# Three quarters' measured products copied by ScalarE and combined after the last superposition; squares by tile; first loads in pieces; one spread moved

## The diff under test

The measured products of quarters 0 to 2 are each copied from PSUM to SBUF by ScalarE (three copies of 128x512 a quarter) and VectorE combines them from there, in a step of its own ("combine"), which the list places behind the last superposition; the last quarter is done as before. The square of a unit's values is made in two halves, one for each tile ("half" and "n2"), instead of one of 128x2048. The forms and the norm of a quarter stand earlier in the list, and the steps of the last quarter, the posts and the outputs in another order. The first loads come in pieces: two for x (whose layout in memory is regrouped), two for w1, two for the first slot of w2r, with wv between them. One of the spreads of probabilities is done inside the third score step, instead of in the qk step that follows.

```diff
--- before.py
+++ after.py
@@ -117,25 +117,24 @@
         else:
             steps += [("wo",)]
         steps += [t[0]]
-        if bt:
-            steps += [("form", bt - 1, 0)]
         if bt < BT - 1:
             steps += [("split", bt + 1, 0)]
-        steps += [t[1], ("n2", u)]
+        steps += [("half", u), t[1], ("n2", u)]
         if bt:
-            steps += [("supT", u - 1)]
+            steps += [("form", bt - 1, 0), ("norm", bt - 1), ("supT", u - 1)]
         steps += [("unit", u)]
         if bt < BT - 1:
             steps += [("split", bt + 1, 1)]
         if bt:
-            steps += [("form", bt - 1, 1), ("norm", bt - 1)]
-        steps += [t[2], ("cosines", u), t[3], ("n2", u + 1), ("super", u), ("moments", u), ("unit", u + 1)]
+            steps += [("form", bt - 1, 1)]
+        steps += [t[2], ("cosines", u), ("half", u + 1), t[3], ("n2", u + 1), ("super", u), ("moments", u), ("unit", u + 1)]
     last = BT - 1
-    steps += [("meas", 0), ("evac", 0), ("cosines", u + 1), ("meas", 1), ("supT", u), ("evac", 1), ("square", 0), ("form", last, 0),
-              ("super", u + 1), ("meas", 2), ("supT", u + 1), ("form", last, 1), ("amp", 0), ("evac", 2), ("square", 1), ("amp", 1),
-              ("meas", last), ("square", 2), ("amp", 2), ("moments", u + 1), ("norm", last), ("evac", last), ("square", last)]
-    steps += [("post", 0), ("pos", 0), ("amp", last), ("post", 1), ("pos", 1), ("norml", 0), ("out", 0), ("norml", 1), ("out", 1)]
-    return steps + [("post", 2), ("pos", 2), ("norml", 2), ("post", 3), ("pos", 3), ("out", 2), ("norml", 3), ("out", 3)]
+    steps += [("meas", 0), ("evac", 0), ("meas", 1), ("evac", 1), ("supT", u), ("cosines", u + 1), ("meas", 2), ("evac", 2), ("super", u + 1),
+              ("supT", u + 1), ("combine", 0), ("form", last, 0), ("form", last, 1), ("combine", 1), ("square", 0), ("square", 1), ("amp", 0),
+              ("combine", 2), ("amp", 1), ("square", 2), ("meas", last), ("moments", u + 1), ("norm", last), ("amp", 2)]
+    steps += [("evac", last), ("post", 0), ("pos", 0), ("square", last), ("post", 1), ("norml", 0), ("amp", last), ("pos", 1), ("out", 0), ("post", 2),
+              ("norml", 1), ("pos", 2), ("norml", 2)]
+    return steps + [("post", last), ("out", 1), ("out", 2), ("pos", last), ("norml", last), ("out", last)]
 
 
 def tiles_of(step):
@@ -172,6 +171,8 @@
                 for h in range(HALVES) for gh in range(2) for x in range(2)]
     if s == "attn":
         return [(("attn", *a, et, r), "ai_ready" if r else "ar_ready", 1) for et in range(KD) for r in range(2)]
+    if s == "meas" and a[0] < BT - 1:
+        return [((s, *a, q), "meas_read", 1) for q in range(3)]
     if s == "inter" or s == "meas":
         return [((s, *a, 0), "i_ready", 1), ((s, *a, 1), "r_ready", 1), ((s, *a, 2), "common_ready", 1)]
     if s == "supT":
@@ -238,7 +239,7 @@
 
     common_at = {}
     for st in steps:
-        if st[0] in ("inter", "evac"):
+        if st[0] == "inter" or st == ("evac", BT - 1):
             common_at[st] = len(common_at)
 
     with ExitStack() as ctx:
@@ -274,7 +275,7 @@
         rnorm = sb("rnorm", [P, BT])
 
 
-        xs = R1[:, 8192:9216].rearrange("p (k b) -> p k b", k=KH)
+        xs = R1[:, 8192:9216].rearrange("p (u k b) -> p u k b", u=BT, k=KH)
         w1s = R1[:, 9216:10240].rearrange("p (e k o) -> p e k o", e=2, k=KH)
         b1s = R1[:, 10240:10752]
         hs = R1[:, 10752:12800].rearrange("p (u f) -> p u f", u=BT)
@@ -453,8 +454,14 @@
             return range(2 * ec, 2 * ec + 2)
 
         def measured(eng, bt):
-            eng.wait_ge(sem("r_ready"), common_at[("evac", bt)] + 1)
-            eng.wait_ge(sem("i_ready"), common_at[("evac", bt)] + 1)
+            if bt < BT - 1:
+                eng.wait_ge(sem("mri_ready"), 2 * (bt + 1))
+            else:
+                eng.wait_ge(sem("r_ready"), common_at[("evac", bt)] + 1)
+                eng.wait_ge(sem("i_ready"), common_at[("evac", bt)] + 1)
+
+
+        raw_m = [R1[:, 1536 * bt:1536 * (bt + 1)].rearrange("p (q f) -> p q f", q=3) for bt in range(BT - 1)]
 
         def values_out(eng):
             for j in range(STAGES):
@@ -474,13 +481,13 @@
         def _(sp):
             src = {"W2": lambda e, np_: (w2r, w2i)[e][:, np_, :], "Wt": lambda t, e: (wk, wq, wv)[t][e], "Wo": lambda i: wo[:, i, :]}
 
-            def first_loads(count):
-                for n, ld in enumerate(loads[:count]):
-                    sp.dma_start(slot(ld), src[ld[0]](*ld[1:])).then_inc(sem(f"slot{n % SLOTS}"), 16)
-
-            sp.dma_start(w1s, w1).then_inc(sem("in_enc"), 16)
+            for e in range(2):
+                sp.dma_start(w1s[:, e], w1[:, e]).then_inc(sem(f"in_enc{e}"), 16)
+
+            sp.dma_start(slot(loads[0])[:, 0:1024], w2r[:, 0, 0:1024]).then_inc(sem("in_first"), 16)
             sp.dma_start(b1s, rows[0:1, 0:512].to_broadcast([P, 512])).then_inc(sem("in_b1"), 16)
-            first_loads(2)
+            sp.dma_start(slot(loads[1]), src["Wt"](*loads[1][1:])).then_inc(sem("slot1"), 16)
+            sp.dma_start(slot(loads[0])[:, 1024:2048], w2r[:, 0, 1024:2048]).then_inc(sem("slot0"), 16)
             sp.dma_start(col[:], cols).then_inc(sem("in_const"), 16)
             sp.dma_start(idn[:], ident).then_inc(sem("in_const"), 16)
             sp.dma_start(b2c[:], b2).then_inc(sem("in_const"), 16)
@@ -596,13 +603,13 @@
             for st in steps:
                 s, a = st[0], st[1:]
                 if s == "enc":
-                    pe.wait_ge(sem("in_enc"), 16)
-                    pe.wait_ge(sem("in_x"), 16)
                     for b in range(BT):
                         key = ("enc", b)
+                        pe.wait_ge(sem(f"in_x{b // 2}"), 16)
                         for e in range(2):
+                            pe.wait_ge(sem(f"in_enc{e}"), 16)
                             for k in range(KH):
-                                mm = pe.matmul(bank(key)[:, e * HID:(e + 1) * HID], xs[:, k, b * P:(b + 1) * P],
+                                mm = pe.matmul(bank(key)[:, e * HID:(e + 1) * HID], xs[:, b, k, :],
                                                w1s[:, e, k, :], start=k == 0, stop=k == KH - 1)
                         mm.then_inc(sem("tile_full"), 1)
                     pe.wait_ge(sem("in_const"), 64)
@@ -803,7 +810,8 @@
 
         @block.scalar
         def _(act):
-            act.dma_start(xs[:], xT).then_inc(sem("in_x"), 16)
+            for j in range(2):
+                act.dma_start(xs[:, 2 * j:2 * j + 2], xT[:, 2 * j:2 * j + 2]).then_inc(sem(f"in_x{j}"), 16)
             act.wait_ge(sem("flag_ready"), 1)
 
             act.activation(small[:, 60:61], two[:], ACT.Copy).then_inc(sem("act_begun"), 1)
@@ -814,7 +822,10 @@
                     sp = splits[split_done]
                     src, dst = split_parts(sp)
                     split_free(act, sp)
-                    loaded(act, ("W2", sp[1], sp[2] // 2) if sp[0] == "W2" else sp[:3])
+                    if sp == splits[0]:
+                        act.wait_ge(sem("in_first"), 16)
+                    else:
+                        loaded(act, ("W2", sp[1], sp[2] // 2) if sp[0] == "W2" else sp[:3])
                     act.activation(dst[:, 0], src, ACT.Copy).then_inc(sem("w_hi_ready"), 1)
                     split_done += 1
                 i = merged_at(st)
@@ -944,7 +955,14 @@
                             key = ("attn", bt, et, r)
                             full(act, key)
                             act.activation(A[:, r, et, :], bank(key), ACT.Identity, bias=bias("boi" if r else "bor", et)).then_inc(sem("ai_ready" if r else "ar_ready"), 1)
-                if s == "inter" or s == "evac":
+                if s == "evac" and a[0] < BT - 1:
+                    if a[0] == 0:
+
+                        full(act, ("inter", BT - 1, *quarter(BT - 1)[-1], 2))
+                    for q in range(3):
+                        full(act, ("meas", *a, q))
+                        act.activation(raw_m[a[0]][:, q], bank(("meas", *a, q)), ACT.Copy).then_inc(sem("meas_read"), 1)
+                elif s == "inter" or s == "evac":
                     key = (*st, 2) if s == "inter" else ("meas", *a, 2)
                     i = common_at[st]
                     full(act, key)
@@ -954,16 +972,21 @@
                     else:
                         act.wait_ge(sem("diag_ready"), 2 * GQ * C)
                     act.activation(sq[:, i % 2, :], bank(key), ACT.Copy).then_inc(sem("common_ready"), 1)
-                if s == "n2":
+                if s == "half" or s == "n2":
+
                     (u,) = a
                     bt, ec = unit_part(u)
-                    n2, y0, y2 = before(u)[0:3]
-                    i = common_at[("inter", bt, *quarter(bt)[2 * (u % 2) + 1])]
+                    tile = quarter(bt)[2 * (u % 2) + (s == "n2")]
+                    i = common_at[("inter", bt, *tile)]
                     act.wait_ge(sem("r_ready"), i + 1)
```

(24 more changed lines are left out.)

## The program it belongs to

```python
# B, IN, HID, D, N, OUT, H = 512, 256, 256, 512, 4, 512, 8
def enc(W1, b1, g, be, W2, b2):
    h = gelu(_ln(x @ W1.T + b1, g, be))
    return (h @ W2.T + b2).reshape(B, N, D)
sr = enc(er...); si = enc(ei...)
qr, qi, kr, ki, vr, vi = heads(sr @ Wq_r.T + bq_r), heads(si @ Wq_i.T + bq_i), ...
ar = qr.kr + qi.ki ; ai = qi.kr - qr.ki          # over the N = 4 states, per batch row and head
w = softmax(sqrt(ar ** 2 + ai ** 2 + 1e-08) * HD ** (-0.5))
attn_r = (w @ vr) @ Wo_r.T + bo_r ; attn_i = (w @ vi) @ Wo_i.T + bo_i
R = einsum('bnd,ned->bne', attn_r, int_Wr) - einsum('bnd,ned->bne', attn_i, int_Wi)
I = einsum('bnd,ned->bne', attn_r, int_Wi) + einsum('bnd,ned->bne', attn_i, int_Wr)
f = cos(arctan2(Ii * Rj - Ri * Ij, Ri * Rj + Ii * Ij)) * strength[..., None]
sup_r = einsum('bijd,bjd->bd', f, R) ; sup_i = einsum('bijd,bjd->bd', f, I)
norm = sqrt(sum(sup_r ** 2 + sup_i ** 2) + 1e-08)  # both are divided by it
mr = sup_r @ meas_Mr.T - sup_i @ meas_Mi.T
mi = sup_r @ meas_Mi.T + sup_i @ meas_Mr.T
out = gelu(_ln(sqrt(mr ** 2 + mi ** 2) @ post_W.T + post_b, post_g, post_be))
```

## The kernel as it stood

| | before |
|---|---|
| median of 3 runs | 718.28 us (717.35 to 718.35) |
| profiled execution: time, span | 720.75 us, 719.0 us |
| mean granted TensorE clock | 0.981 |
| TensorE busy | 671.4 us (93%) |
| VectorE busy | 443.6 us (62%) |
| ScalarE busy | 256.6 us (36%) |
| TensorE busy, 480 to 640 us | 152.85 us, VectorE 138.18 us |
| TensorE busy, 665 to 680 us | 7.87 us, VectorE 12.72 us |
| TensorE busy, 693 to 719 us | 13.78 us, VectorE 18.50 us |
| granted clock, 665 to 680, 680 to 693, 693 to 719 us | 0.82, 0.82, 0.87 |
| moved by DMA, 0 to 20 us | 242 GB/s |

### Profiler output for the unedited kernel

How to read it: one execution, slowest core, us unless ns; L and a number is a source line. 1 busy time by engine, 2 the same in 40 slices (tenths; PEclk the granted TensorE clock), 3 DMA queues, 4 the chain that set the end, 5 groups by cost and what they waited for, 6 DMA issues and landing times. The chain is left out here.

```text
span 719.0 us, 10365 instructions
## 1 busy us (share of the span) xinstructions
PE 671.4 (93%) x4376; PEld 555.0 (77%) x4376; DVE 443.6 (62%) x609; ACT 256.6 (36%) x353; POOL 151.7 (21%) x97
## 2 busy tenths in 40 slices
PE   5989999999999999989999999999998999999693
PEld 4768887878888878868864878887887787899571
DVE  3743342553123466485810468988897989689877
ACT  3471020221234557443422353423542262322323
POOL 1531040213235765806000000023002300000000
PEclk9999999999999999999999999999999999999798
DMA  7365236571033069890151650393036305860001
GB/s 264 132 254 201 118 143 231 183 263 59 1 117 119 1 238 214 225 261 5 60 222 72 242 211 15 144 310 131 0 133 218 118 1 178 305 263 1 1 0 60
DMA packets 20559, 102.70 MB, mean 143 GB/s; under 512 B 2448, under 2 KB 2704, under 8 KB 13472
## 3 DMA queue, kind: packets, MB, share of 16 engines
q1 hardware_dynamic: 17184, 89.95, 36.9%
q10 hardware_dynamic: 3328, 12.08, 4.2%
HBM read 79.98 MB, written 22.04 MB: 142 GB/s over the span
## 5 line engine op out<-in xcount | busy, mean ns | idle before, releaser
L585 PE MATMUL bank<-R_split 128*128 128x512 f32 x1104 | 264.8, 394 | 6.7 <-issue 2.6
L585 PEld LDWEIGHTS bank<-R_split 128*128 128x128 f32 x1104 | 208.5, 190 | 53.5 <-issue 9.8
L769 PE MATMUL bank<-R 128*128 128x256 f32 x768 | 168.1, 380 | 6.8 <-issue 4.3
L769 PEld LDWEIGHTS bank<-R 128*128 128x128 f32 x768 | 145.0, 190 | 28.3 <-issue 9.1
L585 PE MATMUL bank<-R_split,ring_split 128*128 128x512 f32 x336 | 86.2, 392 | 0.0
L585 PEld LDWEIGHTS bank<-R_split,ring_split 128*128 128x128 f32 x336 | 62.9, 188 | 13.3 <-issue 0.2
L1361 POOL TENSOR_TENSOR R_split<-ring,R_split 128x1024 fp32r<-128x1024 f32 x17 | 43.5, 2583 | 123.4 <-ACT R_split L818 107.8
L1372 POOL TENSOR_TENSOR R_split<-R,R_split 128x2048 fp32r<-128x2048 f32 x4 | 21.1, 5274 | 203.8 <-ACT R_split L939 203.8
L1137 DVE COPY R<-bank 128x512 f32<-128x512 f32 x16 | 11.1, 692 | 62.0 <-PE bank L585 59.8
L791 PE MATMUL bank<-R,ring 128*128 128x128 f32 x384 | 46.1, 284 | 1.3 <-ACT R L984 0.8
L791 PEld LDWEIGHTS bank<-R,ring 128*128 128x128 f32 x384 | 45.7, 201 | 1.9 <-issue 1.1
(11 more groups left out here) (134 smaller groups left out, 772.7 us busy)
## 6 DMA issues: line engine op xcount, KB each, us to landing
R<-weight_sums SPq DMA_DIRECT2D x23, 1024.0 KB, 4.8
R<-in_wint SPq DMA_DIRECT2D x21, 1024.0 KB, 6.8
weight_sums<-R SPq DMA_DIRECT2D x20, 512.0 KB, 3.2
values<-R ACTq DMA_DIRECT2D x16, 512.0 KB, 2.6
R<-values SPq DMA_DIRECT2D x8, 1024.0 KB, 16.0
ring<-in_w2r SPq DMA_DIRECT2D x2, 1024.0 KB, 6.6
ring<-in_wv SPq DMA_DIRECT2D x2, 1024.0 KB, 7.5
ring<-in_w2i SPq DMA_DIRECT2D x2, 1024.0 KB, 7.7
```

The lines of the kernel that those rows point to most:

```text
L585: mm = pe.matmul(dst, lhs[x], rhs[y], start=start and n == 0, stop=stop and n == 2)
L769: mm = pe.matmul(bank(key)[:, n * EC:(n + 1) * EC], A[:, q, k, at:at + P], wp_[place][:, n, k, :], start=k == 0 and n == 0, stop=k == KD - ...
```

## Forecast, written ahead of the run

Where the change acts, TensorE was taken as the limit until the last complex products, then VectorE. The terms 1.6 + 4.2 + 0.5 = 6.3 us less gave 712.0 us, between 709.0 and 715.5 us.

## Measured

The edit saved 0.7% of the run time.

| | before | changed |
|---|---|---|
| median | 719.03 us (716.6 to 721.73, 9 runs) | 715.22 us (711.32 to 717.08, 9 runs) |
| ratio | | 0.993, 95% interval 0.991 to 0.9951 |
| profiled execution: time, span | 720.75, 719.0 us | 713.42, 711.6 us |
| mean granted clock | 0.981 | 0.988 |
| VectorE busy | 443.6 us | 443.9 us |

The changed kernel is faster by 0.7%, that is 5.0 us of 719.03 (the interval gives 3.5 to 6.5 us). The medians alone lie 3.8 us apart, which is inside that interval. VectorE is busy for as long as before; it has less idle time.

The account below looks back on a forecast made before the run.

Parts of the forecast that it names:

- the first loads: At the start: with half of w2r sent behind wv, the split products come about 1.6 us earlier, and that is kept.
- the tail: From VectorE's work ahead of the last superposition to the end: the shortened chain gives 4.2 us.
- the squares: In the middle: squares by tile give VectorE slack, the moved norm takes some back; counted as 0.5 us.
- Last transposes 4.3 us earlier: Ahead of the last superposition: evacuations, a combination and a form taken out, a square halved; transposes start 4.3 us earlier.
- VectorE full behind the transposes: Behind the superposition: 3.9 us of combinations come back, VectorE full until about 690 us, last evacuation 3.5 to 5 us earlier.
- The closing chain as long as before: At the end: VectorE's chain stays about as long; two more table loads of 1.28 us lie mostly behind its work.
- One spread of probabilities moved: In the score stage: the spread moved into the scores was counted as nothing.
- The way to the other side: Norm waits some 2 us in three quarters, table loads hit the closing chain: gain gone, 720 us; chance of slower 0.03.

## Looking back

### Why the prediction was right, and which terms were mis-sized

The forecast was 712.0 us, 6.3 us less than the 718.28 us then known, within 709.0 to 715.5 us. Measured were 715.22 us beside 719.03 us for before, ratio 0.993 (0.991 to 0.9951), 5.0 us less. The median lies only 0.3 us inside the range. The mechanism held at each place where the forecast put a gain, but no term had its size: the first loads and the tail were forecast too large, the squares too small. In the traces they are 1.0, 3.5 and 1.35 us, 5.8 us with the small rest, against 1.6, 4.2 and 0.5 us. That the sum came out near is in part luck, as these errors offset each other.

**The main cause.** The time was set at the end by VectorE's work ahead of the last superposition's transposes. The change takes two evacuations of about 1.2 us each, one combination of squares (0.6 us) and one form (0.33 us) from there to the stretch behind the transposes, where VectorE stood idle for 5.3 of 15.9 us. This part alone, put into the kernel before, shortened the stretch from the first measurement to the last transposes from 39.89 to 36.81 us, 3.08 us; taken out of the changed kernel it made the same stretch 3.08 us longer (35.84 to 38.92 us). The ratios to before were 0.9971 (0.9951 to 0.999) with the part alone and 0.9973 (0.9954 to 0.9992) with all but this part, against 0.993 with all. That is 2.1 us with the part alone and 1.9 us with all the rest alone, of 5.0 us. The size per part comes from the traces, since the intervals are wide. The part is the copies together with their new order of steps; the two were not run apart.

**The rest of the gain.** Squares by tile (ScalarE squares each half of a unit's values as soon as its tile is there): with the squares made whole again the third quarter's stretch was 24.15 us instead of 22.87 us, and the stretch to the last transposes 37.00 us instead of 35.84 us, 2.4 us in all. In the last quarter VectorE waited 2.03 us for the full square of 1.91 us; in the changed kernel it waits 1.26 us for a half of 1.06 us. First loads in pieces (half of the first weight goes behind wv): the split products began at 14.98 us instead of 16.00 us, and with this part alone too, with a lead still of 1.03 us at 228 us.

Point by point:

- *First loads, 1.6 us forecast, 1.0 us in the trace.* The forecast was that wv, the weights that TensorE's first split products wait for, comes sooner once 0.5 MB less stands ahead of it, and that the lead is kept. Both held. The size was too large. At the 242 GB/s that the forecast names, 0.5 MB would be 2.1 us; it wrote 1.6 us and had no term for the difference. The 242 GB/s are a mean over 20 us, with 18 GB/s in the first 2 us; from 2 to 14 us the DMA moved 356 GB/s, at which 0.5 MB is about 1.5 us (an estimate), and wv is issued 0.47 us later in the changed kernel, at 2.57 us. ScalarE could begin on wv at 11.39 us instead of 12.41 us, and in one execution with the same pieces only at 12.43 us, so what sets it is not settled.
- *Last transposes 4.3 us earlier by VectorE's shortened work: 4.05 us measured, counted from the first measurement.* The moved steps take 3.33 us in the timeline of the kernel before (forecast 3.4 us), and the halved square gave 0.77 us of wait instead of 0.9 us.
- *VectorE full behind the transposes, with the last evacuation 3.5 to 5 us earlier: held, with 2.4 us of idle time left to VectorE.* Counted from the first measurement the evacuation starts 3.9 us earlier. The time from the transposes to it was 16.05 us in the changed kernel and 15.93 us before, at 13.65 and 10.62 us of VectorE work; 3.0 us of work came back there, where 3.9 us were forecast. So nearly all of what was gained at the transposes arrives at the evacuation.
- *The tail as a whole, 4.2 us forecast, 3.5 us in the trace.* From the first measurement to the end it took 77.55 us instead of 81.06 us. Of the 0.7 us that are missing, 0.25 us lie ahead of the transposes, 0.1 us behind them, and 0.4 us in the close.
- *The closing chain as long as before: nearly.* 25.66 us instead of 25.24 us. With the old closing order it took 25.15 us, so the new order costs 0.5 us in this pair. Two of ScalarE's table loads lie on the chain that ends last in either kernel, so the two added ones are behind VectorE's work, as forecast. What the forecast had not seen is VectorE's step for the first post (the multiplication by the last weight), now ahead of the last square: VectorE waited for it where the last measurement was slow (1.54 us in one execution, 0.82 and 0.75 us in others), and the close then took 26.43 to 27.25 us, against 25.16 to 25.24 us with the old order behind an equally slow measurement.
- *Squares in the middle, 0.5 us forecast, 1.35 us in the trace.* This term was mis-sized by the largest factor. The forecast took the stage as TensorE's, which is busy for 153 of 160 us; but in the third quarter TensorE waited 0.81 us for the summed attention output and 1.86 us for the second transposes, both VectorE's to release. In the changed kernel the first wait is gone and the second is 1.55 us.
- *One spread of probabilities moved, counted as nothing: no gain clear of the spread of the executions.* From the first split products to the last scores, a stretch that holds the moved step, the two kernels differ by 0.07 us. From the second scores to the last it is 66.15 to 66.59 us in three executions with the old place and 65.63 to 66.60 us in five with the new one. The waits of that stage are differently shared out (one of 2.53 us in before, four of 0.36 to 0.76 us in the changed kernel), not less. It wasn't run by itself, so a few tenths of a microsecond either way stay open.
- *The way to the other side* (the norm ahead of the unit step costs 2 us a quarter, and the table loads fall on the closing chain) cost nothing that shows. The norm's wait itself did come: VectorE waited 2.51 to 2.52 us for ScalarE there in each of the three later quarters, where it had waited 0.34 us. But no stretch between two transposes of these quarters is longer than before by more than 0.2 us, so that wait lay in VectorE's slack.

```profile
621.32 0.16 DVE L1043 TENSOR_TENSOR small<-small 128x1 f32<-128x1 f32 x1 [2.51 <-ACT small L1011]
```

**Where the profiled pair misleads.** Its spans differ by 7.4 us, the medians by 3.8 us and the ratio gives 5.0 us. Of the 7.4 us, 1.64 us is the granted clock in the score stage: 128 matmuls took 8.85 us there in one execution of the kernel before, 7.21 us in the changed one, but 8.70 us in an execution with only the closing order undone, and 7.21 us in one of the kernel before with only the loads in pieces. What is left of the 7.4 us is 5.8 us. Other stretches vary as well: from the first split products to the last scores the changed kernel took 310.12 us, and two kernels with the same steps there 308.28 and 308.45 us, with a granted clock of 1.00 instead of 0.97 from 46 to 110 us.

The Trainium skill, "TensorE: Matmul & The Clock Gate", section "Part 1: The HAM clock gate (the "warmup" mystery)", says that a gate sets the clock by how busy TensorE has lately been, with two levels, and that where a change falls differs from run to run of one kernel. The traces here agree: the same 96 records of a measurement took 10.88 us at a granted clock of 1.00, and 12.29 to 13.79 us behind a wait for the last transposes, with 0.89 in the fastest of these and 0.81 in one of 13.34 us; and the 128 matmuls above took 7.21 us in six executions and 8.70 and 8.85 us in two.

### What to carry to other kernels

At the end of a kernel, look for the stretch in which the engine that sets the time has no idle time and the next one in which it has some, and move over what nothing waits for yet; here 3.3 us of work went into 5.3 us of idle time and the end came forward by nearly as much, while a further step of 0.69 us moved over brought the last evacuation no further forward (51.82 us from the first measurement instead of 51.89 us). A busy TensorE (96% in a stage) does not say that the stage is its own: the few waits that are left show who releases it. Compare stretches between the same two events over several executions, since one pair of spans held 1.6 us of clock.

### What the runs showed of the hardware

- A combination of two 128x512 float32 tiles by VectorE took 0.68 us with one operand in PSUM (the evacuation) and 0.68 us with both in SBUF (the combination). The gain is only in when the work is done, none in where its operands lie; ScalarE pays three copies of about 0.6 us a quarter for it instead of one, in idle time.
- A shorter wait did not in proportion bring a faster last measurement: it took 13.71 us behind a wait of 2.36 us, 12.29 and 12.58 us behind 3.08 and 3.09 us, 13.70 us behind 4.05 us, 13.18 us behind 4.24 us, 13.34 to 13.79 us behind 6.17 to 6.35 us, where the same number of matmuls took 10.88 us at a granted clock of 1.00. Behind each of these waits at least 1.4 us were lost, and the loss can't be read from the length of the wait.
- A change of ScalarE's table costs little more than the load's own 1.28 us in this trace, between the instructions on either side:

```profile
697.07 1.28 ACT L1025 ACT_TABLE_LOAD   x1
...
698.37 0.63 ACT L1025 ACTIVATE R<-R 128x512 f32<-128x512 f32 x1
...
699.40 1.28 ACT L1021 ACT_TABLE_LOAD   x1 [0.41 <-ACT R L1025]
```

The gelu starts 0.02 us behind the load. The Trainium skill, "ScalarE: Activation LUTs", section "What ACT_TABLE_LOAD costs", gives about 1283 ns for the load, which agrees, and about 1380 ns of drain beside it, of which this trace shows at most 0.41 us ahead of a load and 0.02 us behind it; the measurement decides here.
